# Attention pooling over 200 keys: the last chunk's probabilities broadcast in float32 without a split, two more units summed off VectorE, another bank plan from step 6, and the mask in three loads

## The chip, the cores and the metric

The kernel runs on the 8 cores of one Trainium2 chip. Each core works on its own 256 of the 2048 batch rows and the cores exchange nothing. The metric is the device time in microseconds of the slowest core.

## The reference

For each of 2048 batch rows there is a query (128 values), 200 keys (128 values each) and a mask of 200 integers. A small network scores each key, a softmax over the 200 scores gives weights, and the output is the weighted sum of the keys.

```python
q = jnp.broadcast_to(query[:, None, :], keys.shape)
att_input = jnp.concatenate([q, keys, q - keys, q * keys], axis=-1)      # 512 wide
h1 = jax.nn.relu(jnp.einsum('bsk,kh->bsh', att_input, W1) + b1)          # 64 wide
h2 = jax.nn.relu(jnp.einsum('bsh,hg->bsg', h1, W2) + b2)                 # 64 wide
scores = (jnp.einsum('bsg,go->bso', h2, W3) + b3)[..., 0]
scores = jnp.where(mask == 0, NEG_INF, scores)
weights = jax.nn.softmax(scores, axis=-1)
output = jnp.einsum('bs,bsd->bd', weights, keys)
```

## The kernel before

The keys lie in memory already turned, 128 feature values on the partitions. A core's 256 rows are 16 **chunks** of 16 rows. A chunk is two **steps** of 8 rows, so there are 32 steps t, and some more steps in which the last chunks are finished (37 in all). A step has two **places**, place 2t and place 2t+1. A ring of 7 buffers holds the keys; the load of chunk n waits until chunk n-7 has been summed.

**Layer 1** (L534): for each row the query is folded into a weight matrix of its own, `we`, so that layer 1 is one float32 matmul of 200 columns per row. The matrices of rows 0 to 127 are made by VectorE: 16 one by one (L625), then 14 **blocks** of 8 rows, each a multiplication (L632) and an addition (L640). The operands of these instructions, `w_key_ps` and `w4_ps`, lie in the last of four PSUM banks, bank 3 (`ps_b3`), so this bank is not free for anything else until block 13 has been added. Blocks 0 to 7 are made ahead, blocks 8 to 13 at places 6 to 9, by the table `later`. GpSimd makes the matrices of rows 128 to 255.

**Layer 2** (L546) is done a step later, **layer 3** (L573) once a chunk, in step 2n+3. ScalarE does the ReLUs (L425 and L435) and the exponential (L444). VectorE puts the mask in (L679), takes the maximum (L683) and the reciprocal of the sum (L686). ScalarE stands in its own order: relu1 of step t, then the exponential if a chunk is due, then relu2 of step t-1. So a late maximum holds back the relu2 behind it, and with it layer 2 of the next step.

**Broadcast and sum**: the probabilities of a row lie on one partition and have to reach all 128. GpSimd splits them (`split_parts`, L340, L343, L345, L351) into three bfloat16 parts that add up to the float32 value. TensorE multiplies them with a selection matrix `sel` (L590). Two batch rows are a **unit**; a chunk has 8 units, and two units are broadcast at each place, each into a PSUM bank. Then VectorE multiplies with the keys and sums, one instruction per row (L699, `sum_rows`). Some units are not summed by VectorE: one unit in each of ten chunks is **folded** on GpSimd, and the four in `HELPED` are **helped**: ScalarE copies the bank to SBUF (L457), GpSimd multiplies with the keys (L360), and ScalarE sums (L465), an instruction per row each. Where the copy or product of a helped unit is to be written, it waits until the unit two before it in the list is done.

**Banks**: `bank_plan` gives out the banks in turn, the one that was used longest ago first. In `free_bank` TensorE waits for whoever read the bank last: VectorE's mask, its sums or ScalarE's copy. A use of bank 3 that has none before it waits for all blocks of weights:

```python
                elif bank == BANKS - 1:

                    pe.wait_ge(we_rows, weights_made(WE_ROWS // 4 - 1))
```

From step 33 on the two banks of layer 1 join. **Order** on every engine is the program's; nothing is reordered. The mask comes in two loads on SyncE's queue, in line with the keys: chunks 0 to 2 after the sixth piece of keys, chunks 3 to 15 just ahead of chunk 6.

Of the kernel before, what the change touches and what calls it, by code (L numbers as in the profile page):

```python
# [30 lines left out]
MASK_AFTER, MASK_FIRST = 5, 3  # L31
# [22 lines left out]
WE_START, W3_AFTER = 8, 3  # L54

# [54 lines left out]
HELPED = [112, 114, 120, 122]  # L110
# [26 lines left out]
def bank_plan():  # L137


    plan, last = {}, {bank: None for bank in range(BANKS)}  # L140

    def take(use):
        bank = next(iter(last))
        plan[use] = bank, last.pop(bank)
        last[bank] = use

    for t in range(LAST_STEP):
        if t == NSTEP + 1:
# [12 lines left out]
def build_program():  # L161
# [6 lines left out]
    with ExitStack() as ctx:  # L168
# [6 lines left out]
        def sem(name):  # L175
            return ctx.enter_context(nc.semaphore(name))
# [9 lines left out]
        sel = sb("sel", [P, 2, R4, H], BF16)  # L186
        neg = sb("neg", [P, 1])
# [32 lines left out]
        mask_loaded = [sem("first_mask_loaded"), sem("rest_mask_loaded")]  # L220
# [11 lines left out]
        sel_ready = sem("sel_ready")  # L232
        neg_ready = sem("neg_ready")
# [31 lines left out]
        def _(sp):  # L265

            def load_mask(part, n0, n1):
# [5 lines left out]
            for i, (n, i0, i1) in enumerate(PIECES):  # L273
                sp.dma_start(ring[:, n, i0 * S:i1 * S], keys[n][:, i0 * S:i1 * S]).then_inc(first_keys[i], 16)
                if i == MASK_AFTER:
                    sp.wait_ge(mask_cleared, 1)
                    load_mask(0, 0, MASK_FIRST)
            for n in range(PIECES[-1][0] + 1, NCH):
                if n == RING - 1:
                    load_mask(1, MASK_FIRST, NCH)  # L280
# [17 lines left out]
        def _(pool):  # L298
# [90 lines left out]
            for n in range(NCH):  # L389
# [7 lines left out]
                split_parts(n)  # L397
# [9 lines left out]
        def _(act):  # L407
# [3 lines left out]
            act.wait_ge(params_loaded, 16)  # L411
            act.wait_ge(qw_done, 1)
# [89 lines left out]
        def _(pe):  # L502
# [74 lines left out]
            def broadcast(units):  # L577


                for k in units:  # L580
                    if k == 0:
                        pe.wait_ge(sel_ready, QUADS)
                    pe.wait_ge(parts_ready, UNITS[k][0] + 1)
                    free_bank("unit", k)
                for j in range(2):
                    for k in units:
                        n, u, q = UNITS[k]
                        pair = slice(64 * (q // 2), 64 * (q // 2 + 1))
                        for half in range(2):
                            mm = pe.matmul(ps_b[BANK["unit", k][0]][half * H:(half + 1) * H, j * SC:(j + 1) * SC],  # L590
                                           sel[pair, q % 2, 2 * u + j, :], parts[pair, n % 2, :],
# [17 lines left out]
        def _(dve):  # L609
            nc.vector.memset(warm[:, :], 0.0).then_inc(warm_ready, 1)  # L610

# [56 lines left out]
            later = {6: [8], 7: [9, 10], 8: [11], 9: [12, 13]}  # L668

            def softmax(n, op):  # L670
# [3 lines left out]
                if op == 0:  # L674
                    dve.wait_ge(l3_done, n + 1)
                    dve.wait_ge(filled, n + 1)
                    if n in (0, MASK_FIRST):
                        dve.wait_ge(mask_loaded[n > 0], 16 * QUADS)
# [85 lines left out]
```

## Time and profile before

| what | value |
|---|---|
| median of 2 runs | 140.51 us (139.55 to 141.47) |
| profiled execution | 139.78 us |
| its span, slowest core (core 1) | 138.2 us |
| spans of the 8 cores | 134.0 to 138.2 us |
| busy share in the span: TensorE, VectorE | 84%, 88% |
| busy share in the span: ScalarE, GpSimd | 70%, 71% |

The span goes from a core's first to its last instruction; the time has 1.58 us more, which lie around it. The time is that of the slowest core, so that what one core loses counts only if this core ends last.

### The profile page before, as it was taken

How to read it: one execution, taken by the hardware profiler on the slowest of the kernel's cores; microseconds unless marked ns; L12 is line 12 of the kernel's file. 1: busy time of each engine (PE TensorE's matmuls, PEld its weight loads, DVE VectorE, ACT ScalarE, POOL GpSimd, SP SyncE). 2: the span in 40 equal slices, each digit the busy share in tenths (PEclk: the TensorE clock that was granted, in tenths of full speed). 3: DMA queues.
4: the chain of work that ended last, by engine and by line, in shares of the span. 5: the costliest groups of instructions: out<-in, count | busy, mean ns of one | idle time of the engine just before them, and what ended most of it. 6: DMA issues, size and time to landing. Idle time of an engine off the chain costs nothing.

```text
span 138.2 us, 5639 instructions; the slowest of 8 cores (134.0 to 138.2 us)
## 1 busy us (share of the span) xinstructions
PE 115.4 (84%) x1547; PEld 66.1 (48%) x1547; DVE 121.8 (88%) x567; ACT 96.9 (70%) x256; POOL 98.6 (71%) x204
## 2 busy tenths in 40 slices
PE   4669687899999799999999995899999999965050
PEld 1145443446555565555656652565565556432010
DVE  1699999999999989898999997478999999999984
ACT  0335682847786876898989898278988989864282
POOL 7799998694989695338576686831868585878860
PEclk9977999779999999999999999689999999999555
DMA  3999999999999999997979797912910000000000
GB/s 66 179 285 294 307 335 332 352 336 322 289 167 341 411 334 300 305 290 279 248 255 274 243 278 233 313 75 52 381 67 7 0 5 5 5 0 0 2 5 21
DMA packets 3822, 27.62 MB, mean 200 GB/s; under 512 B 624, under 2 KB 880, under 8 KB 2080
## 3 DMA queue, kind: packets, MB, share of 16 engines
q1 hardware_dynamic: 3648, 27.22, 63.4%
q8 instruction: 14, 0.23, 0.7%
q14 instruction: 16, 0.13, 0.3%
q10 hardware_dynamic: 144, 0.04, 0.1%
HBM read 27.13 MB, written 0.13 MB: 197 GB/s over the span
## 4 chain that ended last, share of the span: by engine, by line
PE 62%; DVE 22%; issue 11%; DMA 2%; DVEq 1%
PE ps L534 28%; PE ps L546 15%; PE ps_b L590 12%; PE ps_b L573 7%; DVE junk L699 7%; DVE we L632 6%; DVE w_sb L661 3%; DMA par<-params 2%; DVE we L625 2%; DVE we L640 2%; DVE sc L679 1%; PE ps L590 0%; DVEq L698 0%; DVE ps_b L617 0%; DVE nmax L683 0%
## 5 line engine op out<-in xcount | busy, mean ns | idle before, releaser
L699 DVE SCALAR_TENSOR_TENSOR junk<-ring,ps_b 128x200 f32<-128x200 f32 x220 | 80.3, 423 | 4.7 <-PE ps_b L590 4.2
L534 PE MATMUL ps<-ring,we 128*64 128x200 f32 x512 | 55.0, 359 | 4.7 <-DMA ring<-keys 4.3
L425 ACT ACTIVATE h<-ps,bias 128x200 f32<-128x200 f32 x128 | 45.5, 431 | 10.7 <-PE ps L534 10.1
L534 PEld LDWEIGHTS ps<-ring,we 128*64 128x64 f32 x512 | 37.0, 144 | 18.0 <-issue 13.1
L435 ACT ACTIVATE h<-ps,par 128x400 f32<-128x400 f32 x64 | 34.7, 600 | 1.8 <-PE ps L546 1.6
L546 PE MATMUL ps<-h,par 64*64 64x400 f32 x256 | 31.2, 506 | 1.7 <-ACT h L435 1.5
L590 PE MATMUL ps_b<-parts,sel 64*64 64x201 bf16 x492 | 24.9, 263 | 8.3 <-DVE junk L699 4.3
L330 POOL TENSOR_SCALAR we<-par,w_key 128x128 f32<-128x128 f32 x64 | 29.7, 565 | 0.0
L590 PEld LDWEIGHTS ps_b<-parts,sel 64*64 64x64 bf16 x492 | 11.7, 106 | 32.0 <-issue 31.8
L340 POOL TENSOR_SCALAR high<-pr,par 128x201 bf16<-128x201 f32 x16 | 7.0, 438 | 19.5 <-DVE pr L686 19.5
L699 DVE DVE_READ_ACCUMULATOR junk<-ring,ps_b 128x1 f32 x220 | 18.2, 83 | 0.0
L444 ACT ACTIVATE pr<-sc,nmax 128x200 f32<-128x200 f32 x16 | 7.4, 465 | 13.0 <-DVE nmax L683 13.0
L573 PE MATMUL ps_b<-h,w_sb 128*32 128x200 f32 x240 | 13.4, 341 | 0.0
L546 PEld LDWEIGHTS ps<-h,par 64*64 64x64 f32 x256 | 10.1, 135 | 4.4 <-issue 4.0
L351 POOL TENSOR_TENSOR parts<-rest,middle 128x201 bf16<-128x201 f32 x16 | 9.1, 570 | 3.2 <-PE ps_b L590 2.1
L343 POOL TENSOR_TENSOR rest<-pr,high 128x201 f32<-128x201 f32 x16 | 9.1, 569 | 2.4
L369 POOL TENSOR_TENSOR fold_prod<-fold_prob,ring 128x400 f32<-128x400 f32 x10 | 9.6, 965 | 0.0
L632 DVE TENSOR_TENSOR we<-par,ps_b 128x512 f32<-128x512 f32 x14 | 9.5, 682 | 0.0
L640 DVE TENSOR_TENSOR we<-we,ps_b 128x512 f32<-128x512 f32 x14 | 9.5, 683 | 0.0
L573 PEld LDWEIGHTS ps_b<-h,w_sb 128*32 128x32 f32 x240 | 6.3, 110 | 5.9 <-issue 4.6
L345 POOL TENSOR_SCALAR middle<-rest,par 128x201 bf16<-128x201 f32 x16 | 7.0, 437 | 2.8 <-POOL rest L343 2.8
L679 DVE COPY_PREDICATED sc<-mask_sb,ps_b 128x200 f32<-128x200 int32 x15 | 5.8, 384 | 2.8 <-PE ps_b L573 2.1
(43 smaller groups left out, 78.2 us busy)
## 6 DMA issues: line engine op xcount, KB each, us to landing
ring<-keys SPq DMA_DIRECT2D x13, 1600.0 KB, 11.0
ring<-keys SPq DMA_DIRECT2D x4, 800.0 KB, 13.8
ring<-keys SPq DMA_DIRECT2D x4, 400.0 KB, 7.4
mask_sb<-mask SPq DMA_DIRECT2D x4, 121.9 KB
par<-params SPq DMA_DIRECT2D x1, 256.0 KB, 3.4
out<-out_t SPq DMA_DIRECT2D x2, 64.0 KB, 5.0
mask_sb<-mask SPq DMA_DIRECT2D x4, 28.1 KB
par<-params ACTq DMA_DIRECT2D x1, 37.0 KB, 3.6
```

The costliest lines, as they stand in the source:

```text
L330: ins = nc.gpsimd.tensor_scalar(we[:, WE_ROWS:, h], q_t[:, WE_ROWS:], w4[:, h:h + 1], w_key[:, h:h + 1], ALU.mult, ALU.add)
L343: nc.gpsimd.tensor_tensor(rest[:, :], pr[:, b, :], high[:, :], ALU.add).then_inc(split, 1)
L369: nc.gpsimd.tensor_tensor(fold_prod[:, :, :], fold_prob[:, x % 2, :, 0:S], keys_of_unit, ALU.mult).then_inc(fold_multiplied, 1)
L425: ins = nc.scalar.activation(h1[:, t % 2, j, u * S:(u + 1) * S], ps_1[k % 2][:, u * S:(u + 1) * S], ACT.Relu, bias=bias1[:, 2 * k + u:2 * ...
L435: nc.scalar.activation(h2[:, n % 2, t % 2, half, :], ps_2[half][:, 0:QT], ACT.Relu, bias=par[:, B2_AT:B2_AT + 1]).then_inc(relu2_done, 1)
L534: mm = pe.matmul(ps_1[k % 2][half * H:(half + 1) * H, u * S:(u + 1) * S], we[:, r, :], ring[:, n % RING, i * S:(i + 1) * S], start=True, s ...
L546: mm = pe.matmul(ps_2[half][j * H:(j + 1) * H, 0:QT], w2[half * H:(half + 1) * H, :], h1[half * H:(half + 1) * H, t % 2, j, :], start=True ...
L573: mm = pe.matmul(bank[32 * q:32 * (q + 1), 0:S], w3_sb[:, u, :], h2[:, n % 2, q // 2, q % 2, u * S:(u + 1) * S], start=u == 0, stop=u == 1)
L590: mm = pe.matmul(ps_b[BANK["unit", k][0]][half * H:(half + 1) * H, j * SC:(j + 1) * SC], sel[pair, q % 2, 2 * u + j, :], parts[pair, n % 2 ...
L632: nc.vector.tensor_tensor(we[:, r:r + WE_BLOCK, :], q_t[:, r:r + WE_BLOCK].unsqueeze(2).to_broadcast([P, WE_BLOCK, H]), w4_ps.unsqueeze(1) ...
L640: nc.vector.tensor_tensor(we[:, r:r + WE_BLOCK, :], we[:, r:r + WE_BLOCK, :], w_key_ps.unsqueeze(1).to_broadcast([P, WE_BLOCK, H]), ALU.ad ...
L699: nc.vector.scalar_tensor_tensor(out=junk[:, m % JUNK, :], in0=ring[:, n % RING, i * S:(i + 1) * S], scalar=bank[:, j * SC + S:(j + 1) * S ...
```

## The change

There are four edits.

1. `WE_BANK_FREE = 6`: bank 3 is left out of the turn until step 6 and is then the first to be given out. The last blocks of weights move to later places: 9 alone at 7, 10 at 8, 11 at 9, 12 at 10, 13 at 11.
2. The last chunk is not split. TensorE reads the float32 probabilities `pr` and a float32 selection matrix `sel_last`, which picks one of the three copies of each row. VectorE clears this matrix and ScalarE fills it at the start. The broadcast waits for the reciprocal instead of for the parts.
3. `HELPED` gets units 124 and 126, so that four units of the last chunk are helped (120, 122, 124, 126) and VectorE sums the other four.
4. The mask comes in three loads: chunks 0 to 2 after the fifth piece of keys, 3 to 7 ahead of chunk 4, 8 to 15 ahead of chunk 6.

```diff
-MASK_AFTER, MASK_FIRST = 5, 3
+MASK_AFTER = 4
+MASK_LOADS = [(0, 3), (3, 8), (8, 16)]
+MASK_AT = {1: 4, 2: 6}
@@
+WE_BANK_FREE = 6
@@
-HELPED = [112, 114, 120, 122]
+HELPED = [112, 114, 120, 122, 124, 126]
@@ def bank_plan():
-    plan, last = {}, {bank: None for bank in range(BANKS)}
+    plan, last = {}, {bank: None for bank in range(BANKS - 1)}
@@
     for t in range(LAST_STEP):
+        if t == WE_BANK_FREE:
+            last = {BANKS - 1: None, **last}
@@ gpsimd
-                split_parts(n)
+                if n < NCH - 1:
+                    split_parts(n)
@@ scalar, at the start
+            act.wait_ge(sel_last_cleared, 1)
+            for q in range(QUADS):
+                rows = slice(32 * q, 32 * (q + 1))
+                nc.scalar.activation(sel_last[rows, q % 2, :, :],
+                                     par[rows, SEL_AT:SEL_AT + R4].unsqueeze(2).to_broadcast([32, R4, H]), ACT.Copy,
+                                     scale=par[rows, IS2_AT:IS2_AT + 1]).then_inc(sel_last_ready, 1)
@@ tensor, broadcast
-                    pe.wait_ge(parts_ready, UNITS[k][0] + 1)
+                    if UNITS[k][0] < NCH - 1:
+                        pe.wait_ge(parts_ready, UNITS[k][0] + 1)
+                    else:
+                        pe.wait_ge(sel_last_ready, QUADS)
+                        pe.wait_ge(rinv_ready, NCH)
@@
+                        chosen, source = (sel, parts) if n < NCH - 1 else (sel_last, pr)
@@ vector
+            nc.vector.memset(sel_last[:, :, :, :], 0.0).then_inc(sel_last_cleared, 1)
@@
-            later = {6: [8], 7: [9, 10], 8: [11], 9: [12, 13]}
+            later = {6: [8], 7: [9], 8: [10], 9: [11], 10: [12], 11: [13]}
```

**VectorE, places 8 to 12.** The two-operand rows write `we`: first the multiplication, then the addition of a block. `COPY_PREDICATED` is the mask of chunk 1, the rows on `junk` are sums. Before:

```order
L632 TENSOR_TENSOR we<-par,ps_b 128x512
L640 TENSOR_TENSOR we<-we,ps_b 128x512 x2
L679 COPY_PREDICATED sc<-mask_sb,ps_b 128x200
L699 SCALAR_TENSOR_TENSOR junk,out_t<-ring,ps_b 128x200 x2
L683 TENSOR_REDUCE nmax<-sc 128x1
L699 SCALAR_TENSOR_TENSOR junk,out_t<-ring,ps_b 128x200 x2
L686 RECIPROCAL pr<-rsum 128x1
L699 SCALAR_TENSOR_TENSOR junk,out_t<-ring,ps_b 128x200 x12
```

After:

```order
L704 COPY_PREDICATED sc<-mask_sb,ps_b 128x200
L724 SCALAR_TENSOR_TENSOR junk,out_t<-ring,ps_b 128x200 x2
L708 TENSOR_REDUCE nmax<-sc 128x1
L724 SCALAR_TENSOR_TENSOR junk,out_t<-ring,ps_b 128x200 x2
L656 TENSOR_TENSOR we<-par,ps_b 128x512
L664 TENSOR_TENSOR we<-we,ps_b 128x512
L711 RECIPROCAL pr<-rsum 128x1
L724 SCALAR_TENSOR_TENSOR junk,out_t<-ring,ps_b 128x200 x4
L664 TENSOR_TENSOR we<-we,ps_b 128x512
L724 SCALAR_TENSOR_TENSOR junk,out_t<-ring,ps_b 128x200 x8
```

Three instructions on weights, a multiplication and two additions, have moved from ahead of the mask of chunk 1 to behind it, the last of them behind the sums of unit 3.

**TensorE, step 6, from layer 1 to the broadcast of units 4 and 5**, with the semaphores that each row waits for (`we_rows` counts the blocks of weights). Before:

```order
L534 MATMUL ps_10<-ring,we 64x200 [waits keys_loaded3,we_rows,relu1_done]
L534 MATMUL ps_10<-ring,we 64x200 x3
L534 MATMUL ps_11<-ring,we 64x200 [waits we_rows,relu1_done]
L534 MATMUL ps_11<-ring,we 64x200 x3
L590 MATMUL ps_b2<-parts,sel 64x201 [waits parts_ready,rows_summed]
L590 MATMUL ps_b2<-parts,sel 64x201
L590 MATMUL ps_b3<-parts,sel 64x201 x2
```

After:

```order
L552 MATMUL ps_10<-ring,we 64x200 [waits keys_loaded3,we_rows,relu1_done]
L552 MATMUL ps_10<-ring,we 64x200 x3
L552 MATMUL ps_11<-ring,we 64x200 [waits we_rows,relu1_done]
L552 MATMUL ps_11<-ring,we 64x200 x3
L613 MATMUL ps_b3<-parts,sel 64x201 [waits parts_ready,we_rows,rows_summed]
L613 MATMUL ps_b3<-parts,sel 64x201
L613 MATMUL ps_b0<-parts,sel 64x201 x2
```

Unit 4 now goes into bank 3 and waits for `we_rows`, for all blocks; the wait for all blocks that stood at the first broadcast, in step 5, is gone from there, where units 0 to 3 share banks 0 to 2.

**ScalarE, the end of the program**: `COPY fold_prob` is the copy of a helped unit, `ACTIVATE h,out_t` the sum of one row. Before:

```order
L457 COPY fold_prob<-ps 128x402
L444 ACTIVATE pr,rsum<-sc,nmax 128x200
L457 COPY fold_prob<-ps_b 128x402
L465 ACTIVATE h,out_t<-h,fold_prob 128x200 x4
L457 COPY fold_prob<-ps_b 128x402 x2
L465 ACTIVATE h,out_t<-h,fold_prob 128x200 x4
```

After:

```order
L475 COPY fold_prob<-ps 128x402
L462 ACTIVATE pr,rsum<-sc,nmax 128x200
L475 COPY fold_prob<-ps_b 128x402
L483 ACTIVATE h,out_t<-h,fold_prob 128x200 x4
L475 COPY fold_prob<-ps_b 128x402 x2
L483 ACTIVATE h,out_t<-h,fold_prob 128x200 x2
L475 COPY fold_prob<-ps 128x402
L483 ACTIVATE h,out_t<-h,fold_prob 128x200 x2
L475 COPY fold_prob<-ps_b 128x402
L483 ACTIVATE h,out_t<-h,fold_prob 128x200 x4
```

Two copies and four sums more stand behind each other, each copy from the third on behind the sums of the unit two before it.

## Rows read from the trace of the kernel before

**Rows 1.** Cores: span and mean granted TensorE clock

```profile
core 1: 138.2 us, clock 0.927
...
core 3: 134.0 us, clock 0.947
...
core 7: 136.8 us, clock 0.928
```

**Rows 2.** Timeline of core 3, 27 to 36 us: start, us, engine, line, operation

```profile
27.38 0.68 DVE L632 TENSOR_TENSOR we<-par,ps_b 128x512 f32<-128x512 f32 x1
27.97 1.28 DVE L640 TENSOR_TENSOR we<-we,ps_b 128x512 f32<-128x512 f32 x2
29.17 0.38 DVE L679 COPY_PREDICATED sc<-mask_sb,ps_b 128x200 f32<-128x200 int32 x1
29.40 0.37 PE L590 MATMUL ps_b<-parts,sel 64*64 64x201 bf16 x8 [1.81 <-DVE we L640]
...
32.33 0.37 PE L590 MATMUL ps_b<-parts,sel 64*64 64x201 bf16 x8
...
33.24 0.42 DVE L699 SCALAR_TENSOR_TENSOR junk<-ring,ps_b 128x200 f32<-128x200 f32 x1
```

**Rows 3.** Timeline of core 1, 24 to 45 us

```profile
24.69 1.46 PE L546 MATMUL ps<-h,par 64*64 64x400 f32 x8 [1.53 <-ACT h L435]
...
30.17 0.39 DVE L679 COPY_PREDICATED sc<-mask_sb,ps_b 128x200 f32<-128x200 int32 x1
...
33.12 0.37 PE L590 MATMUL ps_b<-parts,sel 64*64 64x201 bf16 x8
...
34.03 0.42 DVE L699 SCALAR_TENSOR_TENSOR junk<-ring,ps_b 128x200 f32<-128x200 f32 x1
...
37.16 0.39 DVE L679 COPY_PREDICATED sc<-mask_sb,ps_b 128x200 f32<-128x200 int32 x1 [0.25 <-PE ps_b L573]
...
44.05 0.38 DVE L679 COPY_PREDICATED sc<-mask_sb,ps_b 128x200 f32<-128x200 int32 x1 [0.32 <-PE ps_b L573]
```

**Rows 4.** Busy times of core 1: stretch, PE, PEld, DVE, ACT, POOL, clock, DMA

```profile
30.20:58.50 28.30, 27.56 (x396) 16.47 (x400) 26.03 (x141) 20.91 (x56) 20.67 (x45) 1.00 1.00 307
58.50:83.50 25.00, 25.00 (x380) 14.87 (x372) 23.67 (x126) 22.54 (x60) 17.02 (x34) 1.00 0.86 270
```

**Rows 5.** Timeline of core 7 at the mask of chunk 3

```profile
45.25 0.38 DVE L679 COPY_PREDICATED sc<-mask_sb,ps_b 128x200 f32<-128x200 int32 x1 [3.38 <-DMA mask_sb<-mask]
45.77 0.55 PE L590 MATMUL ps_b<-parts,sel 64*64 64x201 bf16 x8 [2.89 <-DVE sc L679]
```

**Rows 6.** Busy times of core 7 behind that wait, columns as in rows 4

```profile
46.00:46.50 0.50, 0.50 (x10) 0.25 (x4) 0.50 (x4) 0.00 (x0) 0.00 (x0) 0.50 0.91 384
48.50:49.00 0.50, 0.50 (x6) 0.04 (x2) 0.50 (x4) 0.38 (x2) 0.43 (x1) 0.56 1.03 435
```

**Rows 7.** Timeline of core 1, its end

```profile
128.01 0.44 POOL L340 TENSOR_SCALAR high<-pr,par 128x201 bf16<-128x201 f32 x1
...
131.16 0.82 PE L590 MATMUL ps_b<-parts,sel 64*64 64x201 bf16 x10 [3.29 <-DVE junk L699]
...
131.93 0.43 DVE L699 SCALAR_TENSOR_TENSOR junk<-ring,ps_b 128x200 f32<-128x200 f32 x1 [0.55 <-PE ps_b L590]
...
132.10 0.87 ACT L457 COPY fold_prob<-ps_b 128x402 f32<-128x402 f32 x2
...
132.78 2.16 POOL L360 TENSOR_TENSOR h<-fold_prob,ring 128x200 f32<-128x200 f32 x4 [1.24 <-ACT fold_prob L457]
...
135.03 0.46 ACT L465 ACTIVATE h<-h,fold_prob 128x200 f32<-128x200 f32 x1
135.40 0.19 ACT L465 ACTIVATION_READ_ACCUMULATOR h<-h,fold_prob 128x1 f32 x1
...
135.77 0.42 DVE L699 SCALAR_TENSOR_TENSOR junk<-ring,ps_b 128x200 f32<-128x200 f32 x1
```

**Rows 8.** The page's granted clock in 40 slices of core 1, in tenths

```profile
PEclk9977999779999999999999999689999999999555
```

More of the change, by code:

```diff
@@ L186, in build_program @@
         sel = sb("sel", [P, 2, R4, H], BF16)
+        sel_last = sb("sel_last", [P, 2, R4, H])
         neg = sb("neg", [P, 1])
@@ L219, in build_program @@
         params_loaded = sem("params_loaded")
-        mask_loaded = [sem("first_mask_loaded"), sem("rest_mask_loaded")]
+        mask_loaded = [sem(f"mask_loaded{part}") for part in range(len(MASK_LOADS))]
         first_keys = [sem(f"first_keys{i}") for i in range(len(PIECES))]
@@ L232, in build_program @@
         sel_ready = sem("sel_ready")
+        sel_last_cleared = sem("sel_last_cleared")
+        sel_last_ready = sem("sel_last_ready")
         neg_ready = sem("neg_ready")
@@ L265, in _, with load_mask @@
         def _(sp):
-            def load_mask(part, n0, n1):
+            def load_mask(part):
+                n0, n1 = MASK_LOADS[part]
                 for q in range(QUADS):
@@ L276, in _ @@
                     sp.wait_ge(mask_cleared, 1)
-                    load_mask(0, 0, MASK_FIRST)
+                    load_mask(0)
             for n in range(PIECES[-1][0] + 1, NCH):
-                if n == RING - 1:
-                    load_mask(1, MASK_FIRST, NCH)
+                for part, at in MASK_AT.items():
+                    if n == at:
+                        load_mask(part)
                 if n >= RING:
@@ L588, in broadcast @@
                         pair = slice(64 * (q // 2), 64 * (q // 2 + 1))
+                        chosen, source = (sel, parts) if n < NCH - 1 else (sel_last, pr)
                         for half in range(2):
                             mm = pe.matmul(ps_b[BANK["unit", k][0]][half * H:(half + 1) * H, j * SC:(j + 1) * SC],
-                                           sel[pair, q % 2, 2 * u + j, :], parts[pair, n % 2, :],
+                                           chosen[pair, q % 2, 2 * u + j, :], source[pair, n % 2, :],
                                            start=True, stop=True)
@@ L676, in softmax @@
                     dve.wait_ge(filled, n + 1)
-                    if n in (0, MASK_FIRST):
-                        dve.wait_ge(mask_loaded[n > 0], 16 * QUADS)
+                    for part, (n0, _) in enumerate(MASK_LOADS):
+                        if n == n0:
+                            dve.wait_ge(mask_loaded[part], 16 * QUADS)
                     nc.vector.copy_predicated(sc[:, b, :], mask_sb[:, n, :],
```

## The prediction, made before the changed kernel had run

> **What bounds the kernel now.** I read the cores first, then the timelines of a fast and of a slow one, and last the end. The cores span 134.0 to 138.2 us [rows 1], and the last one counts. Three stretches follow each other. Up to about 30 us VectorE makes weights without a break. The first broadcast waits for them, on core 3 for 1.81 us; the two additions that end the blocks stand at 27.97, and TensorE goes on at 29.40, 0.15 us behind the end of the second [rows 2]. Core 1 has no such wait worth the name, because TensorE was late itself, and puts its mask of chunk 1 at 30.17 instead of 29.17 [rows 2, 3]. From there to about 58 us VectorE is busy 26.03 of 28.30 us and TensorE 27.56 [rows 4]: neither is alone the bound. From 58 us on TensorE is busy without a gap [rows 4]. So TensorE's place in its program at about 36 us is carried to the end, unless something before 58 us gives it back; this is the question on which the forecast turns.
>
> In the middle stretch a chunk takes 44.05 - 37.16 = 6.89 us on core 1, and VectorE waits 0.25 and 0.32 us for layer 3 before it puts the mask in [rows 3]. I read this as a loop: mask, maximum, exponential, the relu2 behind it on ScalarE, layer 2, layer 1, layer 3, mask. Whoever starts this loop late stays late by as much.
>
> **Edit 1, bank 3 from step 6.** At the first broadcast the wait for the blocks goes. It comes back at units 4 and 5. Queued behind it on TensorE are layer 2 of step 5, the broadcast of units 6 and 7, layer 1 of step 7 and layer 3 of chunk 2; VectorE waits for the last of them with its mask, and ScalarE with its relu2.
> Core 1, the slowest: its mask of chunk 1 stays at 30.17, since it waits for layer 3 there. Before, unit 3 was summed when unit 4 began, at 34.03 [rows 3]. Now a multiplication and an addition come in ahead, 27.97 - 27.38 = 0.59 us each [rows 2], so 1.2, and then the last addition, 0.68. That ends at 34.03 + 1.2 + 0.68 = 35.91, and with the 0.15 us above TensorE broadcasts units 4 and 5 at 36.06 instead of 33.12, 2.94 us later. The layer 2 behind it was stretched by some 0.2 us before, since it waited for the relu2 behind the exponential (an estimate from the timeline); that stretch is gone, which leaves **+2.75 us**.
> Core 3, the fastest: VectorE would be free at 27.38, where the multiplication of the last block now leaves its place; TensorE's layer 3 ends at about 29.40 - 1.81 = 27.6. Mask, maximum and sums move ahead by some 1.7 us, so that unit 3 is summed at 33.24 - 1.7 + 1.2 = 32.7, the last block is added at 33.4 and units 4 and 5 are broadcast at about 33.5 instead of 32.33 [rows 2]. That is +1.1, less 0.2 as above, so **+0.9 us**. The slow cores decide, and I take 2.75; the ends are 0.9 and 2.9. The exponential of chunk 1 comes 1.7 us earlier on core 3, which helps nobody, because TensorE stands at units 4 and 5.
>
> **The clock.** The new wait leaves TensorE without work for about 2.5 us, from the end of layer 1 of step 6 to the broadcast (on core 1 from about 33.55, since units 2 and 3 now wait for the sums of unit 0, to 36.06). After the 2.89 us without work on core 7 its granted clock was 0.50, that is 1.2 GHz, and still 0.56 in the mean at 48.5 to 49.0 [rows 5, 6]; on core 3 the clock stayed at 2.4 GHz behind 1.81 us, so 1.81 us do not always do it. That low stretch, from about 45.5 to 48.8 us, is 3.3 us at half the clock, which costs at most 1.65 us. I take **+0.8 us**, half of it; the ends are 0 and 1.65.
> The Trainium skill (TensorE: Matmul & The Clock Gate, "What's actually happening") says that the throttled state is the default and that activity releases it, so that missing work brings it back. By this rule the whole 1.65 us would be due and the time would be 0.85 us above the forecast. Core 7 agrees with it, core 3 does not in its shorter wait.
>
> **Edits 2 and 3, the end.** Before, on core 1: the split begins at 128.01 and the broadcast at 131.16; VectorE still has sums of chunk 14 until 131.38, waits 0.55 us and then does 12 sums from 131.93, the last at 135.77, 0.35 us each. ScalarE's last sum begins at 135.03 and is read out at 135.59 [rows 7].
> Now the first two units need only the reciprocal and their banks, of which the later one is free when unit 115 is summed, at about 128.45; so TensorE can begin at 128.6, 2.5 us earlier. But the burst of two units is in float32 now: 8 matmuls of 201 columns are as many columns as the 4 of 400 in layer 2, which took 1.46 us at the low clock [rows 3], of which some 0.1 is the way through; core 1's clock is low in the last three slices [rows 8]. So 1.35 us a burst: units 120 and 121 are there at 130.05, 122 and 123 at 131.4, the others at 132.9 and 134.3. VectorE has 8 sums left instead of 12, and with its waits ends at about 135.1; it is no longer last. ScalarE is: from the copy of 122 at 131.5 on it has three copies (0.45 each, half of the 0.87 for two [rows 7]) and eight sums (0.48 each) behind each other, with some 0.1 us of waits between, which is 1.35 + 3.85 + 0.2 = 5.4, so 136.9. GpSimd's products (0.54 us, a quarter of 2.16 [rows 7]) lie beside these. VectorE ended before at 136.2, so **+0.7 us**. If the bursts ran at 2.4 GHz, the copy of 122 would begin at about 130.8 and the end be at 136.2: +0. If GpSimd's products ran late by a copy's wait, +1.0. Those are the ends, and I take 0.7, since the low clock is what the page shows there.
> The split itself, 2.5 us of GpSimd, lay beside the sums of chunk 14 on VectorE but for the 0.55 us, so its removal alone can bring little.
> At the start, ScalarE's four fills of `sel_last` lie in its wait for the first product, and VectorE's clearing lies in its wait for the parameters: 0. If that cover were gone it would be less than 2 us on ScalarE, ahead of the first relu1.
>
> **Edit 4, the mask.** Core 7 waited 3.38 us for the mask of chunk 3 [rows 5]; the second load now stands two chunks of keys earlier, and this wait goes. Core 7 ended at 136.8, not last [rows 1], and TensorE's next bound there is the same as on the other cores. So for the slowest core it is 0, with -3.4 as the other end if the core that waits for its mask were last. The first load now stands ahead of the second half of chunk 1 on SyncE's queue; four issues later for one piece of keys, while the DMA engines have keys before it to move. I take 0, up to +0.4.
>
> **The sum.** Core 1: 138.2 + 2.75 + 0.8 + 0.7 = 142.45 us of span, and 1.58 us around it: **144.0 us**. The profiled 139.78 is 0.7 below the median 140.51 and inside the runs; I leave the forecast at its own execution, +2.5% against the median.
>
> **Rivals.**
> *VectorE sets the pace up to 58 us, so that the new wait is given back.* Core 1's VectorE has 26.03 us of work in 28.30, and the moved 1.9 us make 27.9, which still fits in. If TensorE only fills the time until VectorE is done, edit 1 costs 0, and the time is 139.78 + 0.7 = 140.5, up to 141.9 with a part of it. For it: VectorE's 92%. Against it: it waits for layer 3 in every chunk, and TensorE's 27.56 of 28.30. Chance 0.28.
> *Faster: the wait goes and does not come back.* If the last block is added before TensorE has finished layer 1 of step 6, the 1.81 us of core 3 are gained and with them the waits behind; on the slow cores the mask's wait and the gaps of VectorE go too. 138.2 - 1.8 + 1.58 gives 138.0, and 137.0 if the end also gains. It decides at about 2.5 us less work on VectorE between the mask of chunk 1 and the last block, and nothing in the rows offers that. Chance 0.07.
> *The end and the clock at their worst*, with a second low stretch in the middle or the helped chain later: 144.0 + 0.9 + 0.3 and more, above 146.2. Chance 0.06.
> *The forecast*, 141.9 to 146.2: chance 0.59.
>
> **How the numbers follow.** From 139.9 to 146.2 lie the forecast and nearly all of the first rival, more than 8 in 10. A difference of 2% is about what a measurement of this kernel tells from none. Over 2% slower is above 143.3: that takes 0.47 of the forecast's 0.59 and all of the worst case, 0.53. Over 2% faster is below 137.7: 0.05 of the faster rival. The rest, 0.42, is within 2%.
>
> **What would show it.** The first broadcast (now L613) starts right behind layer 3, and the one of units 4 and 5 has a wait of 2 to 3 us on the weights' addition (now L664), on every core. The mask of chunk 2 stands about 2.7 us later than 37.16 on a core like core 1 and 0.9 later on a fast one. A clock of 0.50 stands behind this wait on half of the cores or more. No core waits for the mask of chunk 3. At the end TensorE's broadcast begins some 2.5 us earlier against the reciprocal, its bursts take 1.3 us, and ScalarE's sum (now L483) is the last to finish, after VectorE. The forecast is wrong if the mask of chunk 6 stands where it stood before in spite of the wait, or if the wait is much below 2 us.

## The result, and the profile after

| kernel | median us (runs) | ratio of the comparison, 95% interval |
|---|---|---|
| before | 139.19 (19); in the other two comparisons 138.27 (23) and 138.84 (23) | |
| changed | 141.23 (20) | 1.0104 [1.0070, 1.0138] |
| changed, beside experiments on another chip | 140.89 (5) | 1.0200 [1.0169, 1.0231] |
| changed, a third time | 141.11 (12) | 1.0163 [1.0113, 1.0212] |

The change makes the kernel slower, by 1.0% in the first comparison and by 1.6% in the mean of the three, 2.2 us. The ratios and intervals leave out the executions that took over 1.5% more than the fastest of their kernel, or in which the four cores of one die ran longer at a lower clock (six of the changed kernel's), the medians take all, and the profiles of before, bank_alone, bank_old_blocks, after_fill and five_old_blocks are of such executions. The three intervals don't all overlap, so each holds only the scatter within its own comparison. The forecast was 144.0 us, +2.5%. The sign was right and the size too large: 141.23 lies outside the 141.9 to 146.2 that the prediction gave to its own account, in the stretch that it gave to its first rival.

The cores after, to be read against [rows 1] (span, mean granted clock). The last core is core 7 here; it was core 1 before:

```profile
core 1: 135.3 us, clock 0.959
...
core 6: 137.1 us, clock 0.964
core 7: 138.4 us, clock 0.952
```

Core 1 of the changed kernel, 26 to 38 us, which answers to [rows 2]:

```profile
26.68 0.89 PE L591 MATMUL ps_b<-h,w_sb 128*32 128x200 f32 x16
...
27.49 0.37 PE L613 MATMUL ps_b<-parts,sel 64*64 64x201 bf16 x8
...
27.77 0.39 DVE L704 COPY_PREDICATED sc<-mask_sb,ps_b 128x200 f32<-128x200 int32 x1 [0.34 <-PE ps_b L591]
...
32.35 0.69 DVE L664 TENSOR_TENSOR we<-we,ps_b 128x512 f32<-128x512 f32 x1
...
33.40 0.37 PE L613 MATMUL ps_b<-parts,sel 64*64 64x201 bf16 x8 [2.51 <-DVE we L664]
...
37.34 0.38 DVE L704 COPY_PREDICATED sc<-mask_sb,ps_b 128x200 f32<-128x200 int32 x1 [0.53 <-PE ps_b L591]
```

The first broadcast follows layer 3 with no wait (27.49), and the wait stands at units 4 and 5, 2.51 us long, on the weights' last addition. VectorE masks chunk 1 at 27.77, 6.0 us behind the mask of chunk 0 instead of 7.4.

Core 6 has the same wait and pays more. Its layer 1 of step 7 takes 2.80 us instead of 1.57, its layer 3 1.28 instead of 0.88, and the busy times beside it show why: the third figure from the end of a stretch's row is the granted clock, 0.52 and 0.62, that is 1.2 GHz for some 3.4 of these four microseconds. This answers to [rows 6].

```profile
33.56 0.37 PE L613 MATMUL ps_b<-parts,sel 64*64 64x201 bf16 x8 [2.29 <-DVE we L664]
...
34.91 2.80 PE L552 MATMUL ps<-ring,we 128*64 128x200 f32 x16
...
37.65 1.28 PE L591 MATMUL ps_b<-h,w_sb 128*32 128x200 f32 x16
```

```profile
35.00:37.00 2.00, 2.00 (x14) 1.47 (x16) 1.98 (x12) 1.38 (x4) 2.00 (x6) 0.52 0.99 301
37.00:39.00 2.00, 2.00 (x30) 0.82 (x30) 0.00 (x0) 1.03 (x3) 0.97 (x3) 0.62 1.08 240
```

What makes core 7 the last one was in none of the rows above the prediction. In the middle of layer 1 of step 8 TensorE stands for 2.93 us and waits for nothing that the profile shows:

```profile
37.88 0.90 PE L552 MATMUL ps<-ring,we 128*64 128x200 f32 x8
41.71 0.90 PE L552 MATMUL ps<-ring,we 128*64 128x200 f32 x8 [2.93 <-issue]
```

The end, on core 6, which answers to [rows 7]. The mask of chunk 15 stands at 123.89:

```profile
123.89 0.37 DVE L704 COPY_PREDICATED sc<-mask_sb,ps 128x200 f32<-128x200 int32 x1
...
126.63 1.07 PE L613 MATMUL ps_b<-pr,sel_last 64*64 64x201 f32 x16 [0.70 <-DVE junk L724]
...
129.83 0.49 ACT L475 COPY fold_prob<-ps_b 128x402 f32<-128x402 f32 x1 [1.45 <-POOL h L370]
...
131.31 0.49 ACT L475 COPY fold_prob<-ps 128x402 f32<-128x402 f32 x1
...
132.28 0.42 DVE L724 SCALAR_TENSOR_TENSOR junk<-ring,ps_b 128x200 f32<-128x200 f32 x1
...
132.78 0.49 ACT L475 COPY fold_prob<-ps_b 128x402 f32<-128x402 f32 x1
...
134.61 0.46 ACT L483 ACTIVATE h<-h,fold_prob 128x200 f32<-128x200 f32 x1
134.98 0.18 ACT L483 ACTIVATION_READ_ACCUMULATOR h<-h,fold_prob 128x1 f32 x1
135.25 0.34 SPq L304 DMA_DIRECT2D out<-out_t  x1
```

VectorE's last sum begins at 132.28, ScalarE's at 134.61, and the output leaves at 135.25. The span ends 13.2 to 13.3 us behind the last mask on every core; before it was 12.3 to 12.4.

To compare stages I took, on each of the eight cores, the start of VectorE's 16 masks, which every chunk passes once; mask n is that of chunk n. Means over the eight cores of one profiled execution, in us:

| kernel | mask 0 at | 0 to 2 | 2 to 5 | 5 to 8 | 8 to 15 | last mask to end |
|---|---|---|---|---|---|---|
| before | 22.04 | 15.19 | 21.61 | 19.04 | 45.67 | 12.39 |
| mask_alone | 21.12 | 15.74 | 20.73 | 19.11 | 45.58 | 12.40 |
| tail_alone | 20.85 | 15.24 | 21.36 | 19.13 | 45.72 | 13.21 |
| tail_and_mask | 21.10 | 15.58 | 21.01 | 19.11 | 45.36 | 13.19 |
| edit1_undone_2 | 21.15 | 15.54 | 20.84 | 19.15 | 45.37 | 13.23 |
| bank_alone | 21.81 | 17.22 | 21.76 | 19.04 | 45.06 | 12.42 |
| changed | 21.33 | 16.01 | 21.36 | 19.12 | 45.28 | 13.24 |
| after_again | 21.60 | 17.24 | 21.42 | 19.18 | 45.27 | 13.24 |
| after_third | 20.37 | 16.38 | 21.95 | 19.18 | 45.18 | 13.25 |

bank_alone, changed, after_again and after_third have edit 1 or the whole change. They are 1.25 us longer from mask 0 to mask 2 (16.71 against 15.46 in the mean of the five above), 0.5 longer from 2 to 5 (21.62 against 21.11) and 0.3 shorter from 8 to 15 (45.20 against 45.54). Mask 0 doesn't move. The end costs 0.84 wherever edits 2 and 3 are in.

### The profile page after: what moved, and what is told of

It reads as the page before. It is cut to its first block, busy times and chain, and to the rows that moved or that the text cites. A ratio compares the mean times of both kernels' runs of the same rounds, so it can differ in the third digit from the quotient of the medians.

```text
span 138.4 us, 5728 instructions; the slowest of 8 cores (134.2 to 138.4 us)
## 1 busy us (share of the span) xinstructions
PE 116.8 (84%) x1579; PEld 67.0 (48%) x1579; DVE 118.1 (85%) x560; ACT 101.4 (73%) x270; POOL 98.7 (71%) x204
## 3 DMA queue, kind: packets, MB, share of 16 engines
q1 hardware_dynamic: 3744, 27.22, 60.3%
## 4 chain that ended last, share of the span: by engine, by line
PE 58%; DVE 13%; issue 10%; DMA 9%; ACT 5%; SPq 2%; DVEq 1%; POOL 1%; ACTq 0%; POOLq 0%
PE ps L552 27%; PE ps L564 14%; DVE junk L724 10%; PE ps_b L613 9%; DMA ring<-keys 9%; PE ps_b L591 8%; ACT h L483 2%; ACT h L443 1%; SPq L283 1%; DVE sc L704 1%; DVE nmax L708 1%; POOL h L370 1%; ACT h L453 1%; DVE we L664 1%; ACT pr L462 0%
## 5 line engine op out<-in xcount | busy, mean ns | idle before, releaser
L552 PE MATMUL ps<-ring,we 128*64 128x200 f32 x512 | 52.5, 347 | 7.9 <-DMA ring<-keys 4.8
L552 PEld LDWEIGHTS ps<-ring,we 128*64 128x64 f32 x512 | 35.7, 139 | 20.7 <-issue 17.0
L564 PE MATMUL ps<-h,par 64*64 64x400 f32 x256 | 31.9, 504 | 0.3
L613 PE MATMUL ps_b<-parts,sel 64*64 64x201 bf16 x468 | 22.9, 255 | 4.0 <-DVE we L664 1.9
L613 PEld LDWEIGHTS ps_b<-parts,sel 64*64 64x64 bf16 x468 | 10.8, 104 | 26.6 <-issue 26.3
L350 POOL TENSOR_SCALAR high<-pr,par 128x201 bf16<-128x201 f32 x15 | 6.5, 436 | 18.9 <-DVE pr L711 18.9
L462 ACT ACTIVATE pr<-sc,nmax 128x200 f32<-128x200 f32 x16 | 7.4, 464 | 11.4 <-DVE nmax L708 11.4
L591 PE MATMUL ps_b<-h,w_sb 128*32 128x200 f32 x240 | 13.3, 339 | 0.0
L361 POOL TENSOR_TENSOR parts<-rest,middle 128x201 bf16<-128x201 f32 x15 | 8.6, 570 | 3.0 <-PE ps_b L613 1.9
L353 POOL TENSOR_TENSOR rest<-pr,high 128x201 f32<-128x201 f32 x15 | 8.5, 570 | 2.2
L370 POOL TENSOR_TENSOR h<-fold_prob,ring 128x200 f32<-128x200 f32 x12 | 6.6, 571 | 3.1 <-ACT fold_prob L475 3.1
```

The source lines that it names most:

```text
L361: nc.gpsimd.tensor_tensor(parts[:, b, :], rest[:, :], middle[:, :], ALU.add).then_inc(parts_ready, 1)
L552: mm = pe.matmul(ps_1[k % 2][half * H:(half + 1) * H, u * S:(u + 1) * S], we[:, r, :], ring[:, n % RING, i * S:(i + 1) * S], start=True, s ...
L564: mm = pe.matmul(ps_2[half][j * H:(j + 1) * H, 0:QT], w2[half * H:(half + 1) * H, :], h1[half * H:(half + 1) * H, t % 2, j, :], start=True ...
L591: mm = pe.matmul(bank[32 * q:32 * (q + 1), 0:S], w3_sb[:, u, :], h2[:, n % 2, q // 2, q % 2, u * S:(u + 1) * S], start=u == 0, stop=u == 1)
```

## The experiments

### Each part alone

bank_alone is the kernel before with edit 1:

```
+    last = {..., for bank in range(BANKS - 1)}
+        if t == WE_BANK_FREE:          # 6
+            last = {BANKS - 1: None, **last}
-            later = {6: [8], 7: [9, 10], 8: [11], 9: [12, 13]}
+            later = {6: [8], 7: [9], 8: [10], 9: [11], 10: [12], 11: [13]}
```

> The kernel before with edit 1 only: bank 3 free from step 6, the last four blocks of weights spread over places 8 to 11; mask and end as before. Theory A, formed from the two traces: the new wait at units 4 and 5 costs what it cost on a fast core, because the layer 3 and the mask that come earlier give back the rest: +0.9 to +1.2 us, ratio 1.007 to 1.009. Theory B, the prediction: the price of the late core decides, +2.75 to +3.5 us, ratio 1.020 to 1.025, and something else in the change (the mask) gives about 2 us back. Theory C: VectorE sets the pace up to 58 us and the wait costs nothing, 0 +- 0.3 us, ratio 0.998 to 1.002. All three expect the wait of 2 to 2.5 us itself; A expects mask 2 to stand 15.7 to 16.5 us behind mask 0 (before 14.6 to 15.9).

Measured: 1.0142 [1.0081, 1.0203], +1.96 us, between theory A and theory B; the interval reaches to both. C is out. Core 5 is one of three **late** cores here: TensorE waits for layer 2 at 24.91, and its clock is low behind that. It shows what such a core pays:

```profile
24.91 1.79 PE L549 MATMUL ps<-h,par 64*64 64x400 f32 x8 [2.62 <-ACT h L438]
26.62 2.80 PE L537 MATMUL ps<-ring,we 128*64 128x200 f32 x16
...
30.44 0.39 DVE L682 COPY_PREDICATED sc<-mask_sb,ps_b 128x200 f32<-128x200 int32 x1 [1.97 <-PE ps_b L576]
...
36.07 0.55 PE L593 MATMUL ps_b<-parts,sel 64*64 64x201 bf16 x8 [2.51 <-DVE we L643]
...
38.29 1.93 PE L537 MATMUL ps<-ring,we 128*64 128x200 f32 x14
...
41.41 0.38 DVE L682 COPY_PREDICATED sc<-mask_sb,ps_b 128x200 f32<-128x200 int32 x1 [1.46 <-PE ps_b L576]
```

TensorE is late with layer 3 of chunk 1, because it ran layer 1 at the low clock (2.80 us for 1.57). VectorE waits 1.97 us for it, and everything of VectorE's, the last block too, is pushed back: the broadcast of units 4 and 5 stands at 36.07. The prediction put it at 36.06 on core 1, whose mask 0 stood 0.2 us earlier. In the old plan such a core loses nothing here, since its lateness lies inside the wait for the blocks (core 1 of before: mask 0 to mask 2 in 14.6 us, with 0.23 us of wait).

mask_alone has edit 4 only:

```
+MASK_LOADS = [(0, 3), (3, 8), (8, 16)]
+MASK_AT = {1: 4, 2: 6}
```

> The kernel before with edit 4 only: three loads of the mask, the first one piece of keys earlier. Theory A: the wait of 3.38 us at the mask of chunk 3 was on a core that was not last, but which core has it changes from run to run, so a little is gained: 0 to -0.5 us, ratio 0.997 to 1.000. Theory B: this is what hides the price of edit 1, about -2 us, ratio 0.985. Theory C: 0. All: no wait for the mask at chunk 3.

Measured: 0.9968 [0.9934, 1.0002], some 0.4 us, as A has it, and not clearly apart from nothing. No core waited for a mask at chunk 3. This profile also shows a low stretch behind the wait of 1.81 us of the old plan, which the two cores read for the prediction did not have. Core 1:

```profile
27.73 0.37 PE L594 MATMUL ps_b<-parts,sel 64*64 64x201 bf16 x8 [1.81 <-DVE we L644]
...
29.90 2.46 PE L538 MATMUL ps<-ring,we 128*64 128x200 f32 x16
```

```profile
30.00:32.00 2.00, 2.00 (x14) 1.49 (x16) 1.65 (x9) 1.21 (x4) 1.27 (x3) 0.56 1.06 403
```

Seven of its eight cores take 15.9 us from mask 0 to mask 2, one takes 14.6.

tail_alone has edits 2 and 3 only:

```
-                    pe.wait_ge(parts_ready, UNITS[k][0] + 1)
+                        pe.wait_ge(sel_last_ready, QUADS)
+                        pe.wait_ge(rinv_ready, NCH)
+HELPED = [112, 114, 120, 122, 124, 126]
```

> The kernel before with edits 2 and 3 only: the last chunk broadcast in float32 without a split, six helped units, sel_last made at the start. Theories A and B: +0.7 to +0.9 us, ratio 1.005 to 1.007; from the last mask to the end 13.2 us instead of 12.4, with ScalarE's last sum the last thing. Theory C: the end carries the whole change, +1.3 to +1.5 us, ratio 1.010.

Measured: 1.0116 [1.0059, 1.0173], +1.6 us. That is more than A's 0.7 to 0.9; only the lower end of the interval, 0.8, reaches it. The end itself is 13.1 to 13.3 us behind the last mask on all cores, as A and B have it. tail_and_mask keeps edits 2, 3 and 4 and undoes edit 1.

> The changed kernel with edit 1 undone (edits 2, 3 and 4 stay): bank 3 is in the turn from the start again and the blocks stand at places 6 to 9. Theory A: +0.3 to +0.8 us against the kernel before, ratio 1.002 to 1.006, so that edit 1 is the larger half of the measured +1.45. Theory B: about -1.3 us, ratio 0.990. Theory C: +1.45 us, ratio 1.010, as much as the whole change.

Measured: 1.0025 [0.9985, 1.0064], +0.35 us. B and C fall. Taken from the first comparison's 1.0104, this leaves 0.8% or 1.1 us for edit 1.

### Edit 1: the wait, the bank or the clock

bank_old_blocks is the changed kernel with the old table of blocks:

```
-            later = {6: [8], 7: [9], 8: [10], 9: [11], 10: [12], 11: [13]}
+            later = {6: [8], 7: [9, 10], 8: [11], 9: [12, 13]}
```

> The changed kernel with bank 3 free from step 6, but the blocks of weights at their old places 6 to 9, all ahead of the mask of chunk 1. It tells the new wait apart from the new bank plan. Theory A (the cost of edit 1 is the last block behind the sums of units 0 to 3): the wait of 2.5 us at units 4 and 5 goes, the wait of 1.81 us at the first broadcast doesn't come back, mask 1 stands 7.4 us behind mask 0 again, and units 2 and 3 wait 1 to 2 us for the mask and the sums of unit 0 instead; in time as with edit 1 undone or a little better, ratio 0.995 to 1.003. Rival D (the bank plan itself costs, whatever the blocks do): as the changed kernel, 1.008 to 1.012.

Measured: 1.0004 [0.9967, 1.0040]. Mask 1 stands 7.4 us behind mask 0 and units 2 and 3 wait 1.81 us for sums on four of the cores, 1.04 to 1.49 on the others. The bank plan alone costs nothing; the blocks that were moved behind the sums do.

bank_at_7 is the changed kernel with WE_BANK_FREE = 7.

> The changed kernel with bank 3 free from step 7 instead of 6, the blocks where the change puts them. Units 4 and 5 then take the banks of units 1 and 2 and wait for the sums of unit 2, which stand ahead of unit 3's sums and of the last addition, so TensorE goes on some 1.4 us earlier there, and layer 3 of chunk 2 finds the last block long done. Theory A: the wait at units 4 and 5 is 1.0 to 1.3 us, on junk and no longer on the weights, and the time 0.5 to 1 us under the changed kernel: ratio 1.002 to 1.006 to the kernel before. Theory B (each us of this wait counts and the clock stretch behind it goes too): 0.997 to 1.000. Theory C (VectorE sets the pace, its work is the same): as the changed kernel, 1.008 to 1.012.

Measured: 1.0105 [1.0041, 1.0168]. The waits are what A expected and one more, here on core 6:

```profile
32.35 0.37 PE L613 MATMUL ps_b<-parts,sel 64*64 64x201 bf16 x8 [1.01 <-DVE junk L724]
...
34.34 0.37 PE L613 MATMUL ps_b<-parts,sel 64*64 64x201 bf16 x8 [0.74 <-DVE junk L724]
```

Mask 2 stands 15.0 us behind mask 0 on the five cores at full clock, against 15.6 in the changed kernel. The time of the slowest core can't be told from the changed kernel's 1.0104 to 1.0200. The mean of the eight cores' spans can, since it scatters less: it is 0.7 us above that of before here, and 2.0 and 2.3 us above it in after_third and after_again. So a shorter wait at this place, not on the blocks, does cost less on a mean core, as A has it.

after_again is the changed kernel. after_fill has ten matmuls of zeros in the place of the wait:

```
+                if t == 6:
+                    pe.wait_ge(relu2_done, 9)
+                    for _ in range(10):
+                        pe.matmul(ps_2[0][:, :], warm[:, 0:P], warm[:, :], start=True, stop=True)
                 broadcast(units_at(t, 0))
```

> The changed kernel itself, beside the others on the same chip. All theories: ratio 1.007 to 1.014.

> The changed kernel with ten matmuls of zeros, 128x512 in bfloat16, into a bank of layer 2 ahead of the broadcast of units 4 and 5, so that TensorE has work through most of the 2.5 us of the new wait; the wait itself and what is late behind it stay. It tells the wait apart from the clock behind it. Theory A (the wait costs about 1 us, and the low clock behind it 1.4 to 1.6 us more on the cores that show it): no core has a granted clock of 0.50 behind this place, mask 2 stands 15.6 to 15.8 us behind mask 0 on every core, and the time is 0.5 to 1.0 us under the changed kernel's. Rival F (the clock isn't set by this wait, or its stretch is hidden): as the changed kernel within 0.2 us, with low stretches behind this place on some cores.

Measured: after_again 1.0200 [1.0169, 1.0231], above the expected 1.014. after_fill 1.0223 [1.0183, 1.0262], no gain. What it shows in the trace is half of A. On core 5 the wait is filled and the clock stays up behind it:

```profile
30.58 2.33 PE L629 MATMUL ps<-warm 128*128 128x512 bf16 x10
32.96 0.37 PE L613 MATMUL ps_b<-parts,sel 64*64 64x201 bf16 x8
...
34.31 1.57 PE L552 MATMUL ps<-ring,we 128*64 128x200 f32 x16
```

On all eight cores the granted clock is 1.00 in the 4.5 us ahead of mask 2. In the four profiles with edit 1 and no zeros it is 0.50 to 0.62 between 4.5 and 2 us ahead of mask 2 on 16 of 32 cores. On cores 1, 2, 4 and 5 mask 2 stands 9.6 us behind mask 1, the value without a low stretch; in after_again six of eight have 10.8 or more. On the other four cores of after_fill it is 10.6 to 12.7: there TensorE had waited 1.46 to 2.15 us before layer 1 of step 6, for keys or weights, and the zeros only made the broadcast of units 4 and 5 later. On core 7 that layer ran at the low clock (0.50 at 31.0 to 32.5), which rose during the zeros (1.00 from 33.0):

```profile
29.64 2.93 PE L552 MATMUL ps<-ring,we 128*64 128x200 f32 x16 [1.46 <-DVE we L668]
...
32.51 2.55 PE L629 MATMUL ps<-warm 128*128 128x512 bf16 x10
...
34.98 0.37 PE L613 MATMUL ps_b<-parts,sel 64*64 64x201 bf16 x8
```

So the low stretch does come from the wait, and its removal this way is paid for on the cores that had waited earlier. The expected mask 2 on every core at 15.6 to 15.8 was wrong.

five_fill does the same for the wait of 1.81 us in the old plan, with eight matmuls of zeros at t == 5, on the kernel with five helped units (below).

> The kernel with float32 end, five helped units and three mask loads, edit 1 undone, and eight matmuls of zeros ahead of the first broadcast, where TensorE waits 1.81 us for the blocks of weights. Theory A: the low stretch of 1.3 us that most cores show behind this wait (mask 2 stands 15.9 us behind mask 0 there, and 14.5 without it) goes, so every core has 14.5 to 14.7, and the time is 0.5 to 1.2 us under the one without these matmuls: ratio 0.981 to 0.988. Rival F: 0.990 as without them.

Measured: 1.0011 [0.9977, 1.0045], against 0.9900 without. Five of its cores have 14.6 us from mask 0 to mask 2, where all eight were expected; two have 14.9 and 15.0, and one, which ran at the low clock before, 16.2. Behind the zeros the clock is 1.00 on all eight. The same kernel without the zeros had 14.6 on seven of eight in its profile, so there was little to gain there, and 0.3 to 0.4 us is lost in each of the stretches 2 to 5 and 8 to 15. A's time fell, and its price of the clock was not tested here, since the kernel without zeros hardly had the stretch; why the later stretches grow is open.

after_third and edit1_undone_2 are the changed kernel and the one with edit 1 undone, on one chip. after_early_fill is the changed kernel with five matmuls of zeros ahead of layer 2 of step 3:

```
+                    if t == 4:
+                        for _ in range(5):
+                            pe.matmul(ps_b[2][:, :], warm[:, 0:P], warm[:, :], start=True, stop=True)
                     layer2(t - 1)
```

> The changed kernel once more, on the same chip as the one with edit 1 undone. Expected 1.010 to 1.020. Of eight cores none to three have TensorE at 1.2 GHz at 24 to 29 us; these put mask 2 18.4 to 18.8 us behind mask 0, the others 15.6, or 17.2 where a low stretch follows the new wait.

> The changed kernel with edit 1 undone, once more. Theory G (edit 1 costs 1.0 us on a core at full clock, 2.6 with a low stretch behind the wait, 3.9 on a core that is late already, and the slowest of eight mostly is one of the latter two): 1.2 to 2.2 us under the changed kernel of this call, ratio 1.000 to 1.005. The prediction's own price: 2.75 to 3.5 us under it. Rival A (1.0 us): 0.8 to 1.2 under it.

> The changed kernel with five matmuls of zeros (128x512, bfloat16, into a bank that nothing uses yet) ahead of layer 2 of step 3, where TensorE waits 0.6 to 3 us for the relu2 behind the exponential of chunk 0. Theory G: no core, or one at most, has TensorE at 1.2 GHz at 24 to 29 us any more; mask 1 stands 6.0 us behind mask 0 on all, mask 2 15.6 or 17.2; since the dearest cores are gone, the time is 0.3 to 1.0 us under the changed kernel's. Rival: the early wait doesn't set the clock, late cores are as frequent as before, and the time is the same.

Measured: 1.0163 [1.0113, 1.0212], 1.0022 [0.9974, 1.0070] and 1.0113 [1.0046, 1.0179]. Edit 1 is the difference of the first two, 1.4% or 2.0 us, inside G's 1.2 to 2.2 and the same as bank_alone's 1.96; with the scatter of both, this is 1.0 to 2.9 us. The zeros leave no core with a low clock at 24 to 29 us; mask 1 stands 6.0 us behind mask 0 on five cores and 6.6 on the three where layer 2 follows the zeros without a wait. By the ratios the time is 0.7 us under the changed kernel's, as G says, but the intervals overlap, the mean of the cores' spans is no lower (136.8 us against 136.6), and the changed kernel's own profile had no late core in this comparison. G's late core is shown by the traces; that it is worth 0.7 us isn't.

### The end: how many helped units

Both kernels have edits 2 and 4 without edit 1, with HELPED cut behind 124 or behind 122.

> The kernel before with the mask in three loads and the last chunk in float32, but five helped units (126 goes back to VectorE). Theory A (ScalarE's chain of eight sums and three copies sets the end with six, 11.4 us behind the last mask, against 10.3 for VectorE before): with five VectorE ends 9.9 to 10.0 and ScalarE 9.9 to 10.1 us behind the last mask, the end is 12.0 to 12.2 us behind it instead of 13.3, and the ratio is 0.992 to 0.999. Rival E (the float32 bursts at the low clock set the end, whoever sums): 13.0 or more, ratio 1.000 to 1.004.

> As the one with five helped units, but with the four of the kernel before: edit 2 without edit 3 (and the mask in three loads). Theory A: VectorE has eight sums behind the burst of units 124 and 125 and ends 10.3 to 10.5 us behind the last mask, as before; the end 12.4 to 12.6 us behind it; ratio 0.997 to 1.002. Rival E: 13.0 or more, ratio 1.000 to 1.004.

> The kernel with the float32 end, five helped units and three mask loads, edit 1 undone, on another chip. If its gain is the end's 0.5 us behind the last mask and the mask's 0.3 to 0.4 us, 0.991 to 0.996; the 0.990 of before may hold some luck of its chip.

Measured: tail_five 0.9900 [0.9853, 0.9948], on another chip 0.9865 [0.9815, 0.9916]; tail_four 0.9933 [0.9890, 0.9976]. Ends against the start of the last mask, ranges over the cores, in us:

| helped units, broadcast | VectorE ends | ScalarE ends | span ends |
|---|---|---|---|
| four, split (mask_alone) | 10.4 | 9.8 | 12.3 to 12.4 |
| six, float32 (tail_and_mask) | 8.3 to 9.3 | 11.2 to 11.4 | 13.1 to 13.2 |
| five, float32 (tail_five) | 9.0 to 10.3 | 9.9 to 10.0 | 11.8 to 12.4 |
| four, float32 (tail_four) | 9.8 to 10.4 | 8.2 to 8.3 | 11.8 to 12.4 |

Core 1 of tail_five, whose last mask stands at 120.8, with ScalarE's last sum at 130.16, now 0.7 us behind VectorE's:

```profile
129.42 0.42 DVE L721 SCALAR_TENSOR_TENSOR junk<-ring,ps_b 128x200 f32<-128x200 f32 x1
129.60 0.46 ACT L480 ACTIVATE h<-h,fold_prob 128x200 f32<-128x200 f32 x1
130.16 0.46 ACT L480 ACTIVATE h<-h,fold_prob 128x200 f32<-128x200 f32 x1
130.79 0.34 SPq L301 DMA_DIRECT2D out<-out_t  x1
```

Theory A holds: with six it is ScalarE's chain that is last, and E falls. tail_five beats both kernels, by 1.0% and 1.35% against the kernel before; both are beyond what was expected, 0.992 and 0.991 at best. Its end explains 0.4 us of some 1.6, the mask another 0.4. The mean of the eight cores' spans falls by 1.0 and 0.9 us only, so on a mean core these two are nearly all of it; why the slowest core gains more isn't settled. Five helped units, with the bank plan of edit 1 and the old blocks:

> The changed kernel with five helped units and the blocks of weights at their old places, bank 3 free from step 6. Theory A: the end as with five helped units (11.9 us behind the last mask instead of 13.2), the middle as with the old blocks: ratio 0.988 to 0.994, the same as with the bank plan of before.

Measured: 0.9892 [0.9855, 0.9930], as A has it.

## Why the prediction was right in its direction and wrong in its size

The sum was +4.25 us of span; the first comparison gives 1.45 and the mean of the three 2.2. Its steps in turn:

**The wait returns at units 4 and 5: right.** 2.3 to 2.5 us on four cores of the changed kernel. On the other four it is 0.98 to 1.94, where "on every core 2 to 3" was wrong: on these TensorE had waited before, 0.34 to 1.51 us for the keys of chunk 3.

**Its price, 2.75 us on top of 138.2: the step that failed.** "The slow cores decide, and I take 2.75." The fast core's price was +0.9, and that is what a core at full clock pays: 15.6 us from mask 0 to mask 2 instead of 14.6. The price of a late core is real as well: core 5 of after_again needs 18.4 us there, core 1 of before 14.6, 3.8 more with the clock, where the sum had 2.75 + 0.8. Two things were wrong. The first is that few cores are late. Of 32 cores in the four profiles with edit 1 in the way of the change, 16 have 15.6 to 16.1 us from mask 0 to mask 2, 11 have 16.9 to 17.8, and 5 have 18.4 to 18.9. In the changed kernel's first profile none is in the last group, and the last core, core 7, took 15.7; it was last for the stall of 2.93 us.

The second is the 138.2 us. Core 1 of before was not last because it was late at 30 us; its mask 2, at 37.16, stands ahead of that of four other cores. It needs 48.3 us from mask 8 to the last mask, where the other seven need 44.5 to 45.9. The prediction had TensorE busy without a gap from 58 us on, but its rows 4 end at 83.5, and behind that core 1 stalls in the middle of a broadcast and runs the next layer 1 at the low clock (2.93 us for 1.57):

```profile
84.45 0.26 PE L590 MATMUL ps_b<-parts,sel 64*64 64x201 bf16 x4
87.04 0.28 PE L590 MATMUL ps_b<-parts,sel 64*64 64x201 bf16 x4 [2.33 <-issue]
87.28 2.93 PE L534 MATMUL ps<-ring,we 128*64 128x200 f32 x16
```

A late core of the changed kernel doesn't have to have this as well. Core 5 of after_again is late, and it is the last core; it ends at 139.8, only 1.6 us above the 138.2: 3.8 more up to mask 2 and 0.9 more at the end, but 2.8 less between mask 8 and the last mask and 0.4 less between mask 2 and mask 8. Measured in place of the step: edit 1 with its clock is 2.0 us on the slowest core (1.1 by the first comparison), where the sum had 2.75 + 0.8. On top of this the forecast stood on the one execution of 139.78, and the median of before came out at 139.19; that is 0.6 of the 2.8 us between 144.0 and 141.23.

**The clock, +0.8 (0 to 1.65): the size of one stretch right, the account one-sided.** A low stretch behind the new wait costs 1.6 us (17.2 against 15.6). It is there on 2 of 8 cores in the first profile, on 6 in after_again, late ones included. But the old plan had one too, of 1.3 us behind its 1.81 us. Of the 64 cores in the eight profiles with the old plan and no zeros, 48 wait 1.6 to 1.8 us there, and 31 of these have the low stretch behind it; the 16 that wait 0.33 us or less don't have it. The share differs between executions: seven of eight cores in mask_alone, one of eight in tail_five. The prediction took cores 1 and 3, which don't have it, for the rule, so it charged the new stretch and gave no credit for the old one.
The Trainium skill (TensorE: Matmul & The Clock Gate, "What's actually happening") calls the low state the default, which activity releases. The trace agrees where the zeros fill the wait: the clock behind it is 1.00 on all 16 cores of after_fill and five_fill. But 17 of the 48 waits of the old plan had no low stretch behind them, so the same wait has both outcomes, and the reading in the prediction, the whole 1.65 us on top, would have been further off.

**The end, +0.7: right.** 0.8 to 0.9 us on every core. The broadcast begins 2.74 us behind the last mask instead of 5.3 (131.16 [rows 7] behind a mask at 125.83), so 2.6 earlier (2.5 was said). From the copy of unit 122 to its last read-out ScalarE takes 5.3 us (5.4 was said). It ends 11.3 us behind the last mask; the prediction's 136.9 is 11.1.

**The mask, 0 (-3.4 to +0.4): nearly right.** The wait of core 7 is gone, and the time gained is about 0.4 us, not clearly apart from nothing.

**The rival of VectorE's pace** (edit 1 costs nothing, 140.5 to 141.9) had the better number, and that by luck, since its mechanism is refuted: edit 1 costs 2 us in two separate comparisons. Only 0.3 us are given back, behind mask 8. The faster rival asked for less work on VectorE ahead of the last block. bank_old_blocks has no wait for the blocks at either place, but it waits 1.0 to 1.8 us for sums, and its time can't be told from that of the kernels with edit 1 undone (1.0004 against 1.0025 and 1.0022).

By the parts, 2.0 for edit 1, 0.84 for the end and -0.4 for the mask make 2.4 us, against 2.2 measured. The 0.84 is the end's share read from the traces; tail_alone itself gave 1.6, and with that the parts make 3.2. What stays open: the stall at layer 1 of step 8, why one comparison gives 1.0% and another 2.0%, and why tail_five gains 1.6 us on its slowest core.

## What to carry to other kernels

When a wait moves to a later place, compare the two waits with the low stretches behind both, and read the old one's on all cores, if possible of several executions, before the new one's is charged. Don't add a price to the span of the slowest core before you have read what makes it the slowest: here it was a stall 50 us later than the edited place, and the next execution can have another last core. Take the distribution over the eight cores. And when work is shared out again at the end, list each engine's finish and give away only what makes them equal, here five units instead of six.

## What the runs showed that was not expected

TensorE stalls in the middle of layer 1 of step 8 with no wait that the profile shows, behind the eighth of its 16 matmuls. With the blocks at their old places it is 0.3 to 1.6 us on some cores; with edit 1 it is 0.2 to 3.75 us on some, 2.93 us on core 7 of the changed kernel, 2.93 on core 4 of after_again, 3.75 on a core of bank_alone and 3.20 on core 7 of after_third:

```profile
37.23 0.90 PE L552 MATMUL ps<-ring,we 128*64 128x200 f32 x8
41.34 1.51 PE L552 MATMUL ps<-ring,we 128*64 128x200 f32 x8 [3.20 <-issue]
```

It ends at 40.7 to 42.7 us in these. The stall of core 1 of before at 84 to 87 us is of the same kind: six of the eight cores of that profile have one there, 0.7 to 2.3 us, each behind the fourth of the eight matmuls of a broadcast. In five_fill, with its eight matmuls of zeros ahead, the early stall is eight matmuls earlier, ahead of the first of the 16, on five cores; here core 7:

```profile
37.52 1.57 PE L549 MATMUL ps<-ring,we 128*64 128x200 f32 x16 [1.77 <-issue]
```

So the stall belongs to a place in TensorE's list of instructions and not to the data. The profile lists DMA queues that carry instructions (14 and 16 packets) beside the one of the keys (3744), and the DMA engines are 95% and 96% busy on core 7 of the changed kernel while it stalls. That TensorE waits for its instructions fits this; it remains an inference, and nothing was run to test it.
